# Attention and a mixture of experts on one core: dispatched rows sent unnormalised, and normalised where they are read

## The diff under test

- `x` is kept in the first 128 columns of `pay` (rows of 132), and is scattered as it is; the last two columns, cleared before, carry the row's scale and shift. ScalarE's `normalise_rows` goes.
- In the stage of the experts each loaded row is normalised: half 0 of a tile on VectorE (`normalise_first`, two tiles ahead), half 1 on GpSimd (`normalise_second`, five tiles ahead, in place of the two memsets in `pause`). TensorE's transposes wait for both.
- Four phases of four groups instead of five of 3, 4, 3, 3, 3.
- The low half of each weight matrix is made in 8 pieces of 512 columns, not one of 4096; ScalarE makes the high halves some steps earlier.
- The second half of the answer is read back into a buffer of its own.

```diff
-    PHASES = ((0, 3), (3, 7), (7, 10), (10, 13), (13, 16))
+    AHEAD = 5
+    PHASES = ((0, 4), (4, 8), (8, 12), (12, 16))
...
-        xt = sb("xt", [P, HALF, W])
+        pay = sb("pay", [P, HALF, ROW])
+        xt, rstd_row, shift_row = pay[:, :, 0:W], pay[:, :, W + 2], pay[:, :, W + 3]
...
-        pay = sb("pay", [P, HALF, ROW])
+        other_half = sb("other_half", [P, HALF, W])
...
                 slot, i, opens = scatter_at(n)
-                if slot == 0 and i % R == 0:
-                    pool.wait_ge(xn_ready, i // R + 1)
...
+            def normalise_second(t):
+                pool.wait_ge(rows_loaded[t % IN_BUFS], 16 * (t // IN_BUFS + 1))
+                half = rows_in[t % IN_BUFS][:, 1]
+                nc.gpsimd.tensor_scalar(half[:, 0:W], half[:, 0:W], half[:, W + 2:W + 3], half[:, W + 3:W + 4],
+                                        ALU.mult, ALU.add).then_inc(rows_second, 1)
+
             def pause(t):
-                nc.gpsimd.memset(placed[:], 0.0)
-                nc.gpsimd.memset(ranked[:], 0.0).then_inc(paused, 1)
-                pool.wait_ge(paused, t + 1)
+                if t + AHEAD < TILES:
+                    normalise_second(t + AHEAD)
+                    pool.wait_ge(rows_second, t + AHEAD + 1)
+                else:
+                    nc.gpsimd.memset(placed[:], 0.0).then_inc(paused, 1)
+                    pool.wait_ge(paused, t + AHEAD - TILES + 1)
...
+            for t in range(AHEAD):
+                normalise_second(t)
             for t in range(TILES):
                 send_rows(t)
...
-            def normalise_rows(g, first, stop):
-                act.wait_ge(scales_ready, phase_of(g) + 1)
-                for i in range(g * R + first, g * R + stop):
-                    last = nc.scalar.activation(pay[:, i, 0:W], xt[:, i, :], ACT.Identity, scale=rstd[:, i:i + 1],
-                                                bias=shift[:, i:i + 1])
-                if stop == R:
-                    last.then_inc(xn_ready, 1)
...
+                if s == LAST + 3:
+                    high_weights()
...
-                if s == STEPS - 1:
-                    high_weights()
...
-                nc.vector.scalar_tensor_tensor(w_l[n][:].rearrange("p e b d -> p (e b d)"),
-                                               w_raw[n][:].rearrange("p a r w -> p (a r w)"), hscale[:, n:n + 1],
-                                               w_h[n][:].rearrange("p e b d -> p (e b d)"), ALU.mult, ALU.subtract).then_inc(w_split, 1)
+                for part in range(8):
+                    k = slice(part * NQ, (part + 1) * NQ)
+                    last = nc.vector.scalar_tensor_tensor(flat(w_l[n][:])[:, k], raw[:, k], hscale[:, n:n + 1], flat(w_h[n][:])[:, k],
+                                                          ALU.mult, ALU.subtract)
+                last.then_inc(w_split, 1)
+
+            def normalise_first(t):
+                dve.wait_ge(rows_loaded[t % IN_BUFS], 16 * (t // IN_BUFS + 1))
+                half = rows_in[t % IN_BUFS][:, 0]
+                nc.vector.tensor_scalar(half[:, 0:W], half[:, 0:W], half[:, W + 2:W + 3], half[:, W + 3:W + 4],
+                                        ALU.mult, ALU.add).then_inc(rows_first, 1)
...
                         nc.vector.scalar_tensor_tensor(hl[p][:, b, :], hf[p][:, b, :], hscale[:, 2:3], hh[p][:, b, :],
                                                        ALU.mult, ALU.subtract).then_inc(hl_ready, 1)
+                if s + 2 < TILES:
+                    normalise_first(s + 2)
...
-                    pe.wait_ge(rows_loaded[b], 16 * (t // IN_BUFS + 1))
+                    pe.wait_ge(rows_first, t + 1)
+                    pe.wait_ge(rows_second, t + 1)
```

More of the change, by code:

```diff
@@ L115, in sem @@
             return ctx.enter_context(nc.semaphore(name))
-        xt = sb("xt", [P, HALF, W])
+        pay = sb("pay", [P, HALF, ROW])
+        pay_i = pay[:].bitcast(I32)
+        xt, rstd_row, shift_row = pay[:, :, 0:W], pay[:, :, W + 2], pay[:, :, W + 3]
         shared = sb("shared", [P, HALF, W])
@@ L194, in build @@
         preamble_memory.close()
-        pay = sb("pay", [P, HALF, ROW])
-        pay_i = pay[:].bitcast(I32)
+        other_half = sb("other_half", [P, HALF, W])
         attention_memory = ExitStack()
@@ L289, in build @@
         bias_in = sem("bias_in")
-        bias_ready = sem("bias_ready")
         wrep_transposed = sem("wrep_transposed")
@@ L332, in build @@
         scales_ready = sem("scales_ready")
-        xn_ready = sem("xn_ready")
+        rows_first = sem("rows_first")
+        rows_second = sem("rows_second")
         xn_turned = sem("xn_turned")
@@ L390, in group_after @@
             return u // 2 if u % 2 == 1 and 0 < u < UNITS else None
[L392 to L397, removed]
         def phase_rows(k):
@@ L566, in _ @@
                 for f in range(2):
-                    for back, out_v in ((shared, outputs_v[0]), (pay, outputs_v[1])):
-                        sp.dma_start(back[f * C:(f + 1) * C, k, 0:W], out_v[f, :, k, :]).then_inc(y_in[c], 16)
+                    for back, out_v in ((shared, outputs_v[0]), (other_half, outputs_v[1])):
+                        sp.dma_start(back[f * C:(f + 1) * C, k, :], out_v[f, :, k, :]).then_inc(y_in[c], 16)
             for c in range(TC):
@@ L810, in step @@
             def step(s, p):
-                g, turned = normalised_group(s), group_after(s, 4)
+                turned = group_after(s, 4)
                 unit(s, p, 3, high_p, 2)
@@ L817, in step @@
                 unit(s, p, 1, gate_and_high_v, 0)
-                if g is not None:
-                    normalise_rows(g, 0, 2)
                 if turned is not None:
@@ L823, in step @@
                     unit(s, p, 0, high_x)
-                if g is not None:
-                    normalise_rows(g, 2, R)
                 unit(s, p, 2, high_p, 0)
@@ L985, in logits @@
                             chain.link(nc.vector.tensor_scalar(biasN[:], biasN[:], float(D) ** 0.5, None, ALU.mult))
-                            nc.vector.memset(pay[:, :, W + 2:ROW], 0.0).then_inc(bias_ready, 1)
-                            dve.wait_ge(bias_ready, 1)
                     nc.vector.memset(turn[h // 2][:], 0.0)
@@ L1009, in residual @@
                 k = slice(p * C, (p + 1) * C)
-                dst = xt[k, rows(u, p), :].rearrange("p r w -> p (r w)")
-                nc.vector.scalar_tensor_tensor(dst, G[k, :], brep[k, 0:1], dst, ALU.add, ALU.add).then_inc(res_done, 1)
+                dst = xt[k, rows(u, p), :]
+                nc.vector.scalar_tensor_tensor(dst, G[k, :].rearrange("p (r w) -> p r w", r=R), brep[k, 0:1], dst,
+                                               ALU.add, ALU.add).then_inc(res_done, 1)
             rows_e = lambda n: [P, n, E]
@@ L1031, in phase_scales @@
                 n = phase_rows(k)
-                rsqrt(nc, chain, rstd[:, n], rstd2[:, n], tmp_a[:, n], tmp_b[:, n], scaled, rounds)
+                rsqrt(nc, chain, rstd_row[:, n], rstd2[:, n], tmp_a[:, n], tmp_b[:, n], scaled, rounds)
                 if 2 in rounds:
                     dve.wait_ge(scaled, k + 1)
-                    nc.vector.scalar_tensor_tensor(shift[:, n], mean[:, n], -1.0, rstd[:, n],
+                    nc.vector.scalar_tensor_tensor(shift_row[:, n], mean[:, n], -1.0, rstd_row[:, n],
                                                    ALU.mult, ALU.mult).then_inc(scales_ready, 1)
@@ L1054, in normalise_logits @@
                 along = lambda v: v.unsqueeze(1).broadcast_to(rows_e(n))
-                chain.link(nc.vector.tensor_tensor(a, along(gsum[:]), spread(shift[:, phase_rows(k)], n), ALU.mult))
-                chain.link(nc.vector.tensor_tensor(l, l, spread(rstd[:, phase_rows(k)], n), ALU.mult))
+                chain.link(nc.vector.tensor_tensor(a, along(gsum[:]), spread(shift_row[:, phase_rows(k)], n), ALU.mult))
+                chain.link(nc.vector.tensor_tensor(l, l, spread(rstd_row[:, phase_rows(k)], n), ALU.mult))
                 chain.link(nc.vector.tensor_tensor(a, a, along(bgate_all[:]), ALU.add))
@@ L1218, in _ @@
                 dve.wait_ge(w_high, n + 1)
-                nc.vector.scalar_tensor_tensor(w_l[n][:].rearrange("p e b d -> p (e b d)"),
-                                               w_raw[n][:].rearrange("p a r w -> p (a r w)"), hscale[:, n:n + 1],
-                                               w_h[n][:].rearrange("p e b d -> p (e b d)"), ALU.mult, ALU.subtract).then_inc(w_split, 1)
+                flat = lambda w: w.rearrange("p e b d -> p (e b d)")
+                raw = w_raw[n].rearrange("p a r w -> p (a r w)")
+                for part in range(8):
[8 more added lines that the diff above has]
+                                        ALU.mult, ALU.add).then_inc(rows_first, 1)
             def tile_step(s, _):
@@ L1238, in tile_step @@
                                                        ALU.mult, ALU.subtract).then_inc(hl_ready, 1)
+                if s + 2 < TILES:
```

(4 more changed lines are left out.)

## The program it belongs to

```python
x = x + _L0_conv_ref(_ln_c(x), ...)          # attention over rows, gated, projected
t = _to_tokens(x)
t = t + _L0_ffn_ref(_ln_t(t), ...)           # _ln_t: (t - mean) / sqrt(var + 1e-5) per row

def _L0_ffn_ref(x, Wg, bg, W1, b1, W2, b2):
    top_w, top_i = jax.lax.top_k(xf @ Wg + bg, 2)
    w_dense = jnp.sum(jax.nn.one_hot(top_i, E) * softmax(top_w)[..., None], axis=1)
    for e in range(E):
        h = jax.nn.gelu(xf @ W1[e] + b1[e], approximate=False)
        out = out + w_dense[:, e:e + 1] * (h @ W2[e] + b2[e])
```

## The kernel as it stood

| what | before |
| --- | --- |
| median of three runs | 859.31 us |
| the profiled execution's own time / its span | 866.9 us / 865.1 us |
| TensorE matmul (PE) busy | 616.8 us, 71% |
| VectorE (DVE) busy | 647.4 us, 75% |
| ScalarE (ACT) busy | 599.9 us, 69% |
| GpSimd (POOL) busy | 410.2 us, 47% |
| attention, about 60 to 490 us: PE / DVE / ACT busy | 379 / 348 / 359 us |
| from its end to the first tile at 572.1 us | 82 us, PE idle for nearly all |
| start of one tile to the next in mid-stage (650 us) | 3.10 us |
| load of x: eight DMAs of 512 KB, issue to landing | 12.4 us |

### One profiled run, no edit

The page is one execution under the profiler, slowest core; times in us unless marked ns, Lnnn a source line. Parts: engine busy times, 40 slices in busy tenths (PEclk is TensorE's granted clock), DMA queues, the critical chain, the costliest instruction groups (busy, mean ns, idle before and its releaser), DMA issues. The chain is left out here.

```text
span 865.1 us, 21328 instructions
## 1 busy us (share of the span) xinstructions
PE 616.8 (71%) x6740; PEld 501.1 (58%) x6740; DVE 647.4 (75%) x2355; ACT 599.9 (69%) x1557; POOL 410.2 (47%) x559
## 2 busy tenths in 40 slices
PE   0066899999988899889878410049999999998000
PEld 0012777877777677667767210038888888887000
DVE  4697588898878788887897279029888888899143
ACT  0384799998988699888878440038888888888000
POOL 4001122212355324655646548717888888888300
PEclk9987699997999799898998555569999999999655
DMA  9982970000001000000001002122333333332599
GB/s 201 226 176 89 164 47 2 2 2 1 9 27 33 13 2 17 30 20 30 30 23 33 32 29 85 44 66 61 89 89 89 89 88 86 89 87 62 110 206 287
DMA packets 61778, 62.02 MB, mean 72 GB/s; under 512 B 20803, under 2 KB 51587, under 8 KB 60006
## 3 DMA queue, kind: packets, MB, share of 16 engines
q1 hardware_dynamic: 51478, 42.38, 23.2%
q0 software_dynamic: 8800, 17.98, 6.2%
q10 hardware_dynamic: 1392, 0.30, 0.3%
HBM read 36.18 MB, written 25.26 MB: 71 GB/s over the span
## 5 line engine op out<-in xcount | busy, mean ns | idle before, releaser
L783 ACT ACTIVATE L<-L,lmin 128x128 f32<-128x128 f32 x512 | 159.9, 401 | 0.2
L700 POOL DMA_INDIRECT expert_out<-yo,rows_all x142 | 139.3, 981 | 41.6 <-issue 21.3
L652 POOL DMA_INDIRECT routed<-pay,pos x128 | 135.6, 1060 | 42.6 <-issue 25.9
L631 POOL TENSOR_TENSOR og<-on,rden 128x256 f32<-128x256 f32 x64 | 39.4, 616 | 181.0 <-DVE on L1002 180.3
L875 ACT ACTIVATE hf<-S,b_sb,inv_hscale 128x256 f32<-128x256 f32 x214 | 105.4, 563 | 25.1 <-PE S L1440 24.6
L990 DVE CUSTOM_DVE_ANT_0 L<-S,biasN 128x128 f32<-128x128 f32 x512 | 115.1, 285 | 7.9 <-issue 7.4
L1237 DVE SCALAR_TENSOR_TENSOR hl<-hf,hscale,hh 128x512 f16<-128x512 f32 x142 | 106.8, 752 | 5.1
L975 DVE TENSOR_TENSOR pl<-PT,ph 128x512 f16<-128x512 f32 x128 | 84.9, 684 | 19.4 <-ACT ph L778 18.7
L620 POOL TENSOR_TENSOR xs<-x,xs 64x512 fp32r<-64x512 f32 x32 | 40.5, 1264 | 107.4 <-ACT xs L744 84.1
L1235 DVE TENSOR_SCALAR hh<-hf,hscale 128x512 f16<-128x512 f32 x142 | 75.0, 528 | 20.8 <-ACT hf L875 19.7
L1312 PEld LDWEIGHTS S<-k,q 32*128 32x128 f32 x1024 | 66.7, 198 | 33.9 <-ACT k L765 25.6
(11 more groups left out here) (232 smaller groups left out, 1731.5 us busy)
## 6 DMA issues: line engine op xcount, KB each, us to landing
rows_all<-routed SPq DMA_DIRECT2D x71, 132.0 KB
xt<-in_x SPq DMA_DIRECT2D x8, 512.0 KB, 12.4
shared<-in_L_conv_ln_w SPq DMA_DIRECT2D x8, 512.0 KB, 30.9
lnb_all<-in_L_conv_ln_b SPq DMA_DIRECT2D x8, 512.0 KB, 34.3
shared<-expert_out SPq DMA_DIRECT2D x16, 256.0 KB, 11.5
pay<-expert_out SPq DMA_DIRECT2D x16, 256.0 KB, 10.9
out<-xt SPq DMA_DIRECT2D x16, 256.0 KB, 9.2
expert_out<-yo,rows_all POOLq DMA_INDIRECT x142
```

Of the source, the lines that this page charges most:

```text
L652: pool.indirect_dma_start(routed, bass.IndirectOffsetOnAxis(ap=pos[:, slot, i:i + 1], axis=0), pay[:, i, :], None).then_inc(scattered[slot ...
L700: pool.indirect_dma_start(expert_out, bass.IndirectOffsetOnAxis(ap=row_place[t % IN_BUFS][:, k, W + 1:W + 2], axis=0), yo[t % YO_BUFS][:, ...
L783: last = nc.scalar.activation(L[p][:, h, i, :], L[p][:, h, i, :], ACT.Exp, scale=-1.0, bias=lmin[p][:, h * R + i:h * R + i + 1])
```

## Expected

Small waits shared by TensorE, ScalarE and VectorE bound attention, GpSimd's scatters the hand-over, TensorE the experts at 3.10 us a tile. Attention -12, hand-over +4, experts +5 and -2, start +2: about -3, so 856 us; range 842 to 869 us.

## On the chip

New time over old: 1.155, so slower.

The changed kernel takes 993.91 us (median of ten runs, 989.99 to 997.14) against 860.84 us for the kernel before beside it (ten runs, 855.14 to 864.26): a ratio of 1.155, 95% interval 1.152 to 1.159. The profiled executions have spans of 995.8 and 865.1 us.

A forecast was written before the change was run, and what follows sets the result against it.

The forecast's parts named there:

- The step that failed: Experts: VectorE's new operation, 0.34 us against 0.27 us idle, lengthens a tile by about 0.07 us, plus 5 us over 71 tiles.
- The rival that was named: Experts: VectorE and GpSimd block each other when normalising; 3.3 us a tile, 867 to 872 us; slower by over 1%: 0.21.
- +5 for the tiles: Experts: each tile grows by about 0.07 us, plus 5 us over 71 tiles.
- -2 for GpSimd's end: Experts: GpSimd exchanges two memsets for one operation and gains a little at the end, minus 2 us.
- Attention, minus 12: Attention: 10 us from normalisations leaving ScalarE, 2 us from one phase's small VectorE operations fewer; minus 12 us.
- Hand-over, plus 4: Attention to experts: eight more scatters plus 10 us, low weights in pieces minus 4, less left over about minus 2.
- Start, plus 2: Kernel start: x lands in rows of 512 bytes with gaps, plus 2 us by estimate.
- The end of the kernel: Last stage: only trades rows of 512 bytes with gaps between reads and stores; no time counted.

## Afterwards

### Why the prediction was wrong

The forecast was 856 us, in the main no change; the kernel takes 993.91 us, 133.1 us more than before.

**The main cause is a wait that closed a loop, and the forecast did not have it.** In VectorE's step s the changed kernel puts the normalisation of tile s+2 last, behind hh and hl of tile s (the two float16 halves of what the first layer and gelu give), and TensorE may not transpose tile s+2 before it. But TensorE works in order: in step s+1 it transposes tile s+2 first and only then runs the first layer of tile s+1. So that layer waits, though its own input is long ready, until hl of tile s is done; and its result must pass through gelu, hh and hl before the next one may start. What had overlapped across tiles now runs one after the other: 5.12 us a tile against 3.10, and 375.2 us in the stage against 239.2. With the same normalisation moved to the head of VectorE's step and nothing else changed the kernel took 861.61 us, the same as before (ratio 1.0018, interval 0.9989 to 1.0048); with it three tiles ahead instead of two, 856.7 us; and with only such a wait, on a memset of 0.06 us, put into the kernel before, 979.97 us.

**The step that failed: "VectorE is idle for 0.27 us in a tile, and its new operation should take 0.34 us, so a tile grows by about 0.07 us".** The operation was sized rightly (0.33 us). But the sum asked only whether the work fits into the free time of an engine. It did not ask what the operation stands behind in its engine's order, and who waits for it; the wait was put at nothing, and it cost 136.0 us in the stage. Two tiles ahead sounds like distance; in the kernel before, the transposes of a tile waited only for its load, which hangs on sends of eight tiles earlier, while hl was needed only by the second layer, which TensorE reaches after the next first layer. The diff shows the operation's place and the new wait. The Trainium skill, page Perfetto Trace Analysis, section Optimization Strategy, says to look at the gaps of the engine in question, find the semaphore that it waits for, and see how that dependency could start sooner; the trace agrees: the gap of 1.63 us before a tile's transposes names the normalisation, and with the normalisation moved sooner the gap is gone.

**The small growth of a tile was forecast for a reason that the runs do not bear out.** The sum took 0.34 us of work less 0.27 us of idle time. But VectorE was free for more: in mid-stage before (610 to 710 us) it was busy for 88.95 us of 100, so about 0.34 us of a tile of 3.10 were free, just what the operation needs. With the loop opened by the move, a tile takes 3.22 us for most of the stage, but 3.08 us in a stretch near its end with the same operations; there TensorE is busy throughout (20.00 us of 20), as before the change, and the work as such adds nothing. In the long part VectorE is busy for 146.7 us of 150 and TensorE for 146.3.

**The rival that was named, VectorE and GpSimd holding each other up at 3.3 us a tile, is real, but small.** In the changed kernel, with GpSimd's normalisation replaced by a memset, a tile fell only from 5.12 to 5.05 us (987.5 us in all), as VectorE's hl fell from 0.787 to 0.751 us. With the loop opened, the tiles of 3.22 us are those in which GpSimd's normalisation runs into hh and hl, and in those of 3.08 us it runs almost wholly ahead of them. That this meeting makes the 0.14 us between them is argued from the timelines; no run moved GpSimd's operation alone. So the forecast of the stage, net plus 3 us (+5 for the tiles, -2 for GpSimd's end), came out with the loop opened (243.2 us against 239.2: +5.7 from the first transposes to the last, -1.8 behind them), with luck in the +5. By the forecast's own terms this rival's time was also too high: 14 us in place of 5 gives about 865 us, not 867 to 872.

**Attention, minus 12.** ScalarE lost its 64 normalisations; the forecast counted on 10 us of the 25.5 that they took in attention, and 2 us for one phase less. From the start of the first unit to that of the last, GpSimd's operation on xs (the low half of a unit's input) took 383.1 and 379.4 us in the two profiles with the old front part (the kernel before, without and with the bare wait), and 374.1, 374.3, 368.0 and 368.7 us in the four with the new one (the changed kernel and its three variants): 10 us less by the means. The direction and about the size were right; how much of it is ScalarE's and how much that of the phases was not separated.

**Hand-over, plus 4.** The pieces of the low weights did what was counted on: two scatters of 5.19 and 4.10 us became scatters of 1.45 and 1.02 us among seven in the time of the weights, up to 7 us less waiting ((5.19 - 0.97) + (4.10 - 0.97)), where 4 us were counted. From the last operation on xs to the first tile it took 119.0 and 115.0 us with the old front part and 116.8 to 116.9 us with the new: no difference by the means, in spite of eight more scatters behind the last phase, where plus 4 was forecast.

**Start, plus 2.** This figure was worked out from no row, and it was too small. With rows of 512 bytes in steps of 528 the last part of x was ready for its statistics at 27.39 to 27.64 us, not at 23.65 and 24.02 us, and the first unit began 4 us later by the means (73.0 to 74.4 us against 70.0 and 69.7). The end of the kernel, said to be neutral, took 1.6 us more in the profiles before and after.

So the first tile began 6.9 us sooner in the profile after (565.2 against 572.1 us), and 6 us sooner by the means of two profiles and four, with a spread as large; with 2 us lost at the end, the other terms were small in a change that lost 136 us between.

### What to carry to other kernels

Before an operation is put into an idle slot of an engine, write down what stands ahead of it in that engine's order and which engine waits for it: if the path from the waiter's output back to the operation goes round inside one tile, and is longer than the work of the busiest engine, its whole length becomes the tile's time, however short the operation is. In a pipeline of in-order engines, put what the next tile needs ahead of what the present one computes, or take it one tile earlier. The sign in this profile was that no engine was full, all near six tenths or below, and that the idle time of each ended at another of them.

### What the runs showed of the hardware

A large VectorE operation holds up a scatter (an indirect DMA) that GpSimd starts beside it, and the size of the operation sets for how long: beside two weight splits of 128 x 4096 (4.48 us each) a scatter took 5.19 and 4.10 us; beside the same work in pieces of 128 x 512 (about 0.74 us each) it took 1.45 and then 1.02 us, against 0.97 us in the median of all. Each of these four ended 0.84 to 0.85 us after the end of the VectorE operation in which it had started. The pieces cost VectorE 10.69 us for the sixteen, against 8.88 us for the two. The Trainium skill, page SBUF — State Buffer, section SBUF: two separate sides, says that VectorE and GpSimd share a pair of ports, that either a GpSimd operation or a VectorE operation of certain kinds (one with two inputs from SBUF among them, against a GpSimd operation that reads SBUF) holds the pair for its whole instruction, and that the other one fully blocks. The trace agrees in the length of the holds; it does not show the port itself.

VectorE's operation with a scale and a shift for each partition took 0.33 us on 128 x 128 elements (float32 to float32), and hh, four times as wide with one scale (float32 to float16), 0.48 us. Four times the width cost 0.15 us more; by an estimate from these two, most of the 0.33 us does not come from the width, though the forms differ.
